# Masked target attention: every stage by halves of a window, masking moved to GpSimd, load order changed

**Profiler page.** One profiled execution on the slowest core, in us unless ns is written; L12 is line 12 of the kernel. 1 busy time (PEld: TensorE's weight loads), 2 busy tenths in 40 slices (PEclk: granted clock), 3 DMA queues, 4 the chain that ended last, 5 costly groups with the idle time before them and its releaser, 6 DMA issues.

```text
span 272.3 us, 9111 instructions
## 1 busy us (share of the span) xinstructions
PE 222.4 (82%) x3912; PEld 116.7 (43%) x3912; DVE 246.7 (91%) x198; ACT 76.0 (28%) x191; POOL 52.7 (19%) x83
## 2 busy tenths in 40 slices
PE   2578788989788795988789697888969697888996
PEld 1113434535344452544345353434435353434664
DVE  0689799999999999999999999999999999999950
ACT  4003602314051512305051411405140330504231
POOL 5000022040402204040310404040120404022040
PEclk9999997999999999999999999999999999999998
DMA  7999999999999999999999999999999999999402
GB/s 261 437 425 423 427 424 424 427 418 425 426 427 427 427 423 423 431 425 427 429 423 421 425 432 427 429 423 421 425 431 431 421 427 423 427 429 425 180 2 77
DMA packets 11387, 107.92 MB, mean 396 GB/s; under 512 B 1392, under 2 KB 2800, under 8 KB 3312
## 3 DMA queue, kind: packets, MB, share of 16 engines
q1 hardware_dynamic: 11088, 107.22, 93.5%
q10 hardware_dynamic: 288, 0.55, 0.6%
HBM read 107.24 MB, written 0.52 MB: 396 GB/s over the span
## 4 chain that ended last, share of the span: by engine, by line
issue 65%; POOL 17%; DMA 10%; PE 4%; DVE 1%; SPq 1%; POOLq 1%; ACT 0%
DMA hist<-history 10%; POOL sums L165 7%; POOL sums L169 5%; POOL sums L171 3%; PE ps_c L393 2%; POOL sums L173 2%; DVE turned L293 1%; PE ps_score L383 1%; POOL picked L177 0%; PE ps_out L462 0%; PE ps_turn L450 0%; POOLq L181 0%; SPq L120 0%; SPq L112 0%; POOLq L166 0%
## 5 line engine op out<-in xcount | busy, mean ns | idle before, releaser
L293 DVE STREAM_TRANSPOSE turned<-hist 128x3072 f32<-128x3072 f32 x62 | 208.3, 3360 | 7.7 <-DMA hist<-history 4.8
L383 PE MATMUL ps_score<-hist,g_cols 128*32 128x400 f32 x1024 | 104.0, 526 | 42.0 <-DMA hist<-history 42.0
L393 PE MATMUL ps_c<-turned,w_all 128*32 128x256 f32 x1536 | 89.0, 379 | 0.5 <-ACT w_all L211 0.5
L393 PEld LDWEIGHTS ps_c<-turned,w_all 128*32 128x32 f32 x1536 | 50.4, 110 | 39.8 <-issue 11.6
L383 PEld LDWEIGHTS ps_score<-hist,g_cols 128*32 128x32 f32 x1024 | 28.1, 112 | 89.4 <-DMA hist<-history 55.8
L165 POOL TENSOR_TENSOR sums<-sums,const 128x640 f32<-128x640 f32 x15 | 18.9, 1258 | 205.9 <-ACT sums L227 205.9
L211 ACT COPY w_all<-ps_at 32x448 f32<-32x448 f32 x60 | 31.4, 523 | 70.5 <-PE ps_at L420 70.0
L227 ACT COPY sums<-ps_c 128x320 f32<-128x320 f32 x32 | 13.6, 426 | 97.4 <-PE ps_c L408 97.4
L302 DVE STREAM_TRANSPOSE turned_rest<-hist 128x128 f32<-128x128 f32 x64 | 17.2, 269 | 0.0
L420 PEld LDWEIGHTS ps_at<-const,att 128*32 128x32 f32 x720 | 12.5, 114 | 7.6 <-DVE att_rest L326 5.1
L204 ACT ACTIVATE msk_own<-msk,const 128x200 f32 (+1 forms) x32 | 13.1, 455 | 7.0 <-DMA msk<-mask 6.6
(11 more groups left out here) (49 smaller groups left out, 70.0 us busy)
## 6 DMA issues: line engine op xcount, KB each, us to landing
hist<-history SPq DMA_DIRECT2D x63, 1600.0 KB, 11.4
hist<-history SPq DMA_DIRECT2D x2, 800.0 KB, 6.1
msk<-mask SPq DMA_DIRECT2D x8, 200.0 KB, 10.6
out<-outs SPq DMA_DIRECT2D x1, 480.0 KB, 2.5
tgt_t<-target_t ACTq DMA_DIRECT2D x1, 448.0 KB, 3.9
w_s<-weights SPq DMA_DIRECT2D x1, 128.0 KB, 2.6
const<-consts ACTq DMA_DIRECT2D x1, 86.0 KB, 2.8
tgt_t<-target_t SPq DMA_DIRECT2D x1, 64.0 KB, 3.7
```

Of the source, the lines that this page charges most:

```text
L293: nc.vector.transpose(turned[:, p * STEPS + s].rearrange("p n j c -> p n (j c)"), hist[:, s].rearrange("p t r l -> p (t r) l")[:, :, 0:MAI ...
L383: op = nc.tensor.matmul(ps[t * COLS:(t + 1) * COLS, 0:2 * L], g_cols[:, p, t, s, q, :], hist[:, s, t, 2 * q:2 * q + 2].rearrange("p i l -> ...
L393: nc.tensor.matmul(ps_c[u][t * COLS:(t + 1) * COLS, 0:CU], w_all[:, j, t, u].rearrange("p g r -> p (g r)"), turned[:, slots, t * PAIRS:(t ...
```

**Old kernel.**

- median of 3 runs: 275.09 us (274.39 to 275.23)
- the profiled execution's own time: 274.12 us
- its span in the trace: 272.3 us
- PE busy: 222.4 us (82%)
- DVE busy: 246.7 us (91%)
- ACT busy: 76.0 us (28%)
- POOL busy: 52.7 us (19%)
- DMA: 107.92 MB, mean 396 GB/s over the span
- history queue: 93.5% of 16 engines' span

**Computes.**

```python
Q = target_item @ W_q
K = jnp.einsum('bld,da->bla', history_sequence, W_k)
V = jnp.einsum('bld,da->bla', history_sequence, W_v)
scores = jnp.einsum('ba,bla->bl', Q, K) / SCALE      # SCALE = sqrt(128)
scores = scores * mask[:, 0, :]
attention = relu(scores)
out = jnp.einsum('bl,bla->ba', attention, V)
out = out @ W_o + target_item
```

**Change tried.**

- The history has eight buffers instead of four, and a buffer is loaded again when the sums of its half window are done. The transposed history has four slots instead of eight, so a transpose waits for the sums of the same half of the window before.
- The scores of each half window go to a bank of their own, with one element of 200 columns in a matmul instead of two.
- ScalarE reads the scores of a half to SBUF and converts the mask to float; GpSimd multiplies the two. Relu is applied by ScalarE when it places the weights. VectorE keeps the transposes and the addition of the target.
- TensorE turns weights and sums by half windows in all windows. The order of its work in a window is changed, and all six products for g come ahead of the first score. The first window begins with an empty half (zeros) in place of a half of a window before it.
- In the load queue the first half step of history comes first, then weights and the first targets, then the second half step. ScalarE issues the loads of the constants and of the remaining targets after its first copy.

```diff
-        hist = sb("hist", [P, STEPS, TILES, PAIRS, L])
-        turned = sb("turned", [P, 2 * STEPS, TILES * PAIRS, JS, SQ])
+        hist = sb("hist", [P, 2 * STEPS, TILES, PAIRS, L])
+        turned = sb("turned", [P, STEPS, TILES * PAIRS, JS, SQ])
...
 # sync (load queue)
-            sp.dma_start(w_s[:]..., weights).then_inc(weights_loaded, 16)
-            sp.dma_start(tgt_t[:, 0:FIRST], target_t[:, 0:FIRST]).then_inc(tgt_first_loaded, 16)
+            for h, arrived in ((0, first_loaded), (1, loaded[0][0])):
+                sp.dma_start(hist[:, 0, 2 * h:2 * h + 2]..., history[0, :, h * n:(h + 1) * n]).then_inc(arrived, 16)
+                if h == 0:
+                    sp.dma_start(w_s[:]..., weights).then_inc(weights_loaded, 16)
+                    sp.dma_start(tgt_t[:, 0:FIRST], target_t[:, 0:FIRST]).then_inc(tgt_first_loaded, 16)
+            for s in range(1, 2 * STEPS):
+                load(s, s // STEPS, s % STEPS)
+                if s == 1:
+                    load_masks(0)
...
-                    sp.wait_ge(scored, free)
-                    sp.wait_ge(rest_done, free)
-                    load(chunk, s)
+                    if s % 2 == 0:
+                        used = value((w - 2) * 2 + s // 2 + 2)
+                        sp.wait_ge(ctx_done, used)
+                    load(chunk, p, s)
...
 # gpsimd
+            def attend(w, u):
+                pool.wait_ge(raw_read, 2 * w + u + 1)
+                pool.wait_ge(msk_rest_made, w + 1)
+                pool.wait_ge(at_done, 2 * w + u + 1)
+                nc.gpsimd.tensor_tensor(att[:, L:L + SQ]..., rest, msk_rest[:]..., ALU.mult)
+                nc.gpsimd.tensor_tensor(att[:, 0:L], raw[:, u], msk_f[:], ALU.mult).then_inc(att_ready, 1)
...
+            def window(w):
+                spread_rest(w)
+                attend(w, 0)
+                pick_sums(w - 1)
+                attend(w, 1)
...
 # scalar
+            def read_scores(w, u):
+                act.wait_ge(scored, w * STEPS + 2 * u + 2)
+                nc.scalar.copy(raw[:, u], ps_score[u][:, 0:L]).then_inc(raw_read, 1)
...
             def window(w, p, pair):
-                place_weights(w - 1)
-                read_csum(w - 2)
-                if not isinstance(w, int) or w < WINDOWS - 1:
+                place_weights(w - 1, 1)
+                place_mask(w, pair)
+                if not isinstance(w, int) or 0 < w < WINDOWS - 1:
                     place_g(w + 1, 1 - p)
-                place_mask(w, pair)
-                read_sums(w - 1, 0)
+                read_scores(w, 0)
                 read_sums(w - 1, 1)
+                place_weights(w, 0)
+                read_csum(w - 1)
+                read_scores(w, 1)
+                read_sums(w, 0)
...
 # vector
-                ge(dve, ctx_done, 2 * (w - 2) + s // 2 + 1)
+                ge(dve, ctx_done, 2 * w + s // 2)
...
-            def attend_scores(w, ps):
-                nc.vector.tensor_tensor(masked[:]..., ps[:, 0:2 * L], msk_own[:]..., ALU.mult)
-                nc.vector.tensor_tensor(att[:], masked[:, 0, :], masked[:, 1, :], ALU.max)
-                nc.vector.tensor_tensor(att_rest[:]..., rest, own, ALU.mult)
...
 # tensor
-            def window(w, p):
-                score(w, p, 0)
-                turn_weights(w - 1)
-                turn_picked(w - 2)
-                score(w, p, 1)
-                sum_first(w - 1, 1 - p, 0)
-                sum_second(w - 1, 1 - p, 0)
-                product(w - 2)
-                score(w, p, 2)
-                sum_first(w - 1, 1 - p, 1)
-                sum_second(w - 1, 1 - p, 1)
-                score(w, p, 3)
+            def window(k, p):
+                w = k * 2 + p
+                turn_weights(w - 1, 1)
+                score(k, p, 0)
+                sum_first(w - 1, 1)
+                score(k, p, 1)
+                sum_second(w - 1, 1)
+                turn_weights(w, 0)
+                score(k, p, 2)
+                sum_first(w, 0)
+                turn_picked(w - 1)
+                score(k, p, 3)
+                sum_second(w, 0)
+                product(w - 1)
...
             find_g(0, ps_at, 0, FIRST)
             find_g(1, ps_turn, 0, FIRST)
-            for s in range(3):
-                score(0, 0, s)
             pe.wait_ge(tgt_rest_loaded, 16)
...
             last = WINDOWS - 1
+            turn_weights(last, 1)
+            turn_sums(last, 0)
+            sum_first(last, 1)
+            sum_second(last, 1)
+            turn_sums(last, 1)
+            pe.wait_ge(out_ready, last)
+            product(last)
```

More of the change, by code:

```diff
@@ L25 @@
 SU = CU + 2 * SQ
+STEP = TILES * PAIRS * L
 HALF = P // 2
@@ L29 @@
 REMAIN = (B // 2 - FIRST) // 2
[L31 removed]
+C_ID, C_OWN, C_PICK, C_END = 0, 128, 160, 170
 def attention_kernel(nc, target_t, history, mask, weights, consts, out):
@@ L74, in attention_kernel @@
         ident = const[:, C_ID:C_ID + P]
-        loaded, first_loaded = [sem(f"hist_loaded{s}") for s in range(STEPS)], sem("first_loaded")
+        loaded = [[sem(f"hist_loaded{p}{s}") for s in range(STEPS)] for p in range(2)]
+        first_loaded = sem("first_loaded")
         weights_loaded, const_loaded = sem("weights_loaded"), sem("const_loaded")
@@ L83, in attention_kernel @@
         g_placed = sem("g_placed")
[L84 to L86 removed]
+        scored, raw_read = sem("scored"), sem("raw_read")
+        msk_placed, msk_rest_made = sem("msk_placed"), sem("msk_rest_made")
+        att_ready = sem("att_ready")
         turned_done, rest_done = sem("turned_done"), sem("rest_done")
         at_done, w_placed = sem("at_done"), sem("w_placed")
[L89 to L91 removed]
+        ctx_done = sem("ctx_done")
+        sums_read, picked_done = sem("sums_read"), sem("picked_done")
         csum_done, csum_read = sem("csum_done"), sem("csum_read")
[L93 removed]
+        product_done = sem("product_done")
+        own_done, halved, quartered, paired = (sem(n) for n in ("own_done", "halved", "quartered", "paired"))
+        out_ready = sem("out_ready")
         def ge(eng, s, value):
@@ L104, in value, with load @@
                 return x if isinstance(x, int) else sp.snap(x)
-            def load(chunk, s):
-                sp.dma_start(hist[:, s].rearrange("p t r l -> p (t r l)"),
-                             history[bass.ds(chunk, 1)].rearrange("o p n -> (o p) n")).then_inc(loaded[s], 16)
+            def load(chunk, p, s):
+                sp.dma_start(hist[:, p * STEPS + s].rearrange("p t r l -> p (t r l)"),
+                             history[bass.ds(chunk, 1)].rearrange("o p n -> (o p) n")).then_inc(loaded[p][s], 16)
             def load_masks(k):
@@ L113, in load_masks @@
                              mask[bass.ds(k, 1)].rearrange("o p n -> (o p) n")).then_inc(msk_loaded, 16)
-            sp.dma_start(w_s[:].rearrange("a k d -> a (k d)"), weights).then_inc(weights_loaded, 16)
-            sp.dma_start(tgt_t[:, 0:FIRST], target_t[:, 0:FIRST]).then_inc(tgt_first_loaded, 16)
-            half = TILES // 2 * PAIRS * L
-            for h, arrived in ((0, first_loaded), (1, loaded[0])):
+            n = STEP // 2
+            for h, arrived in ((0, first_loaded), (1, loaded[0][0])):
@@ L120, in _ @@
                 sp.dma_start(hist[:, 0, 2 * h:2 * h + 2].rearrange("p t r l -> p (t r l)"),
[L121 to L127, removed]
+                             history[0, :, h * n:(h + 1) * n]).then_inc(arrived, 16)
+                if h == 0:
+                    sp.dma_start(w_s[:].rearrange("a k d -> a (k d)"), weights).then_inc(weights_loaded, 16)
+                    sp.dma_start(tgt_t[:, 0:FIRST], target_t[:, 0:FIRST]).then_inc(tgt_first_loaded, 16)
@@ L128, in window @@
+            for s in range(1, 2 * STEPS):
+                load(s, s // STEPS, s % STEPS)
+                if s == 1:
+                    load_masks(0)
+            def window(w, p, masks=None):
+                if masks is not None:
+                    pair, placed = value(masks), value(w - 1)
+                    sp.wait_ge(msk_placed, placed)
+                    load_masks(pair)
                 for s in range(STEPS):
[L129 to L133, removed]
@@ L147, in _ @@
+                    load(chunk, p, s)
+            with sp.Fori(1, WINDOWS // 2) as k:
+                window(k * 2, 0, k)
+                window(k * 2 + 1, 1)
             sp.wait_ge(out_ready, WINDOWS - 1)
-            sp.dma_start(out[:, 0:B // 2 - HALF], outs[:, 0:B // 2 - HALF]).then_inc(out_stored, 16)
+            sp.dma_start(out[:, 0:B // 2 - HALF], tgt_t[:, 0:B // 2 - HALF]).then_inc(out_stored, 16)
             sp.wait_ge(out_ready, WINDOWS)
-            sp.dma_start(out[:, B // 2 - HALF:], outs[:, B // 2 - HALF:]).then_inc(out_stored, 16)
+            sp.dma_start(out[:, B // 2 - HALF:], tgt_t[:, B // 2 - HALF:]).then_inc(out_stored, 16)
@@ L177, in pick_sums @@
                 nc.gpsimd.tensor_tensor(picked[:], flat[:, 0:n], flat[:, 4 * n:5 * n], ALU.add).then_inc(picked_done, 1)
```

(179 more changed lines are left out.)

111 lines of the change are left out of this document (38 added, 73 removed).

**Forecast.** The prediction took history loads, ending near 254.8 us, as the bound; an 8.4 us chain to 263.2 and 5.1 us to the end gave a span of 268.3 instead of 272.3 us. Likeliest time 271.2 us, range 267.5 to 276.5.

**Outcome.** Slower: a run takes 0.85% more time than it did.

| | before | after |
|---|---|---|
| median | 274.9 us | 277.23 us (276.21 to 278.28, 8 runs) |
| ratio to before | 1 | 1.0085, 95% interval 1.0064 to 1.0107 |
| profiled span | 272.3 us | 275.7 us |
| PE / DVE / ACT / POOL busy | 222.4 / 246.7 / 76.0 / 52.7 us | 236.2 / 234.1 / 93.5 / 85.2 us |

What follows compares the result with a forecast made beforehand.

Steps and rivals of the forecast that it cites:

- the change moves no byte less, so 254.8 us stays: End of the history loads: expected to stay near 254.8 us, leaving only the 17.5 us behind it to win.
- The start's debt: Start of the run: PE waits for all small inputs and early scores take 2.89 us, so it begins several us behind.
- strongest way to the other side: Whole run: hand-overs take about 15.6 us a window, the early 6 us debt stays, time 277.5 us; slower had chance 0.22.
- The hand-overs: Each window: PE, ScalarE and GpSimd passing work on, about 14.6 us against 15.4 us of loading.
- its chain: Behind the last landing: score, reading, masking, turning, copying and sums, 8.4 us, to 263.2 us; then 5.1 us to the end.
- VectorE came late to the last step of before: End of the run before the change: maskings among VectorE's transposes delay it; the last score runs at 256.85 us.
- the forecast 268.3 us: Whole run: predicted span after the change, instead of 272.3 us, 4 us less.
- the forecast of 271.2 us: Whole run: likeliest time, range 267.5 to 276.5 us; faster by over 0.3% had chance 0.70.

**Why the prediction was wrong.**

**The step that failed: "the change moves no byte less, so 254.8 us stays".** The forecast took the end of the loads as fixed, because the load queue had always been full. It had been full because buffers came back in time, and the change touched just that: a buffer now comes back when its half window is summed. The loads faded at 259.9 us instead of 254.8 us. Of these 5 us, 4.2 were lost between 34 and 69 us, where the rate fell to 338 to 388 GB/s from 425. The rest was lost in the first 9 us, in which 2.25 MB were loaded instead of 2.74 MB.

**The main cause is the late load of the remaining targets.** In the changed kernel ScalarE issues that load behind its first copy, which waits for a clearing of 3.5 us; it is issued at 5.0 us instead of 1.2, behind loads of five steps of history instead of none, it lands at 15.3 us, and every score now waits for it. The first score runs at 20.9 us instead of 9.1, the first buffer is given back at 37.1 us, when the eight loads queued at the start have run out. With ScalarE's two loads (the constants and these targets) alone issued first, as before the change, the kernel took 271.93 us instead of 277.23 us and the dip was gone. With weights and first targets alone put back ahead of the history it took 276.26 us and the dip stayed. With the late start kept, but each buffer given back once it is scored and transposed, it took 273.48 us without the dip: it takes both, the late start and the late return of buffers.

**The start's debt was mis-sized.** The forecast spoke of "several us" for the start and of 6 us in its strongest way to the other side. The first score came 11.8 us later. The diff shows ScalarE's loads behind the copy, but the forecast did not cost the clearing of a doubled tile, nor the wait behind a queue filled at once: before the change the same 448 KB landed in 3.9 us with no history issued ahead of them, now in 10.4 us. The trace shows what these 10.4 us held. The DMA view of the kernel after (queue, packets, MB, share of 16 engines; q1 is SyncE's load queue, q10 ScalarE's), from 5 to 8.5 us, from 8.5 to 11.5 us and from 12 to 14.5 us:

```profile
q1 hardware_dynamic: 248, 1.06, 88.8%
...
q1 hardware_dynamic: 100, 1.21, 94.5%
q10 hardware_dynamic: 80, 0.05, 5.7%
...
q1 hardware_dynamic: 181, 0.64, 62.4%
q10 hardware_dynamic: 175, 0.47, 46.6%
```

ScalarE's queue moved nothing until 8.6 us; issued first, it moved its first packet 1.3 us after the issue. Then came the 85 KB of constants, which stand ahead of the targets in the queue, until 12.8 us; the rows of the targets ran from 11.8 to 14.4 us. The Trainium skill (DMA: Bandwidth & Descriptors, "Queues, rings and completion order") says that each DMA engine goes in turn between the queues that have work, one packet at a time. From 8.5 to 11.5 us the trace agrees with that: 80 packets of ScalarE's queue beside 100 of SyncE's, but 0.05 MB beside 1.21 MB, for a packet of constants is a row of 0.7 KB and one of history a row of 12.5 KB. So turns by packets give a queue of short rows few bytes. Why ScalarE's queue moved nothing before 8.6 us stays open.

**The hand-overs were right.** The sum of 14.6 us a window (its terms were not given) was measured as 14.57 us while TensorE was catching up. The forecast let the debt be paid within half of the windows; the chain of waits of the kernel after goes over from TensorE to the loads at about 150 us, after some nine of sixteen windows:

```profile
147.49 1.29 PE ps_c L380 x24
149.62 18.98 DMA hist<-history
```

The slower way that the forecast named, hand-overs of 15.6 us and a debt that stays until the end, did not happen; that its 277.5 us lie near the measured 277.23 us is chance. What the debt cost came to the end by way of the loads, not of TensorE.

**The end of the run was right in its chain and wrong where it starts.** The forecast put the last landing where the rate of the loads ends, at 254.8 us, and behind it 8.4 us from the last score to the end of the last sums and 5.1 us from there to the end, 13.5 us together, 4 us less than the 17.5 us of before. It held that VectorE came late to the last step of before. The timeline of the kernel after:

```profile
261.83 0.43 PE L417 MATMUL ps_turn<-const,picked 128*64 128x128 f32 x2 [0.33 <-POOL picked L203]
...
262.34 1.56 PE L372 MATMUL ps_score<-hist,g_cols 128*32 128x200 f32 x32
...
266.56 1.43 ACT L245 ACTIVATE w_all<-ps_at 32x224 f32<-32x224 f32 x4 [0.76 <-PE ps_at L407]
...
268.13 2.80 PE L380 MATMUL ps_c<-turned,w_all 128*32 128x256 f32 x48 [0.93 <-ACT w_all L245]
270.72 0.32 PE L396 MATMUL ps_c<-turned_rest,w_all 128*32 128x64 f32 x8
...
273.85 0.35 SPq L156 DMA_DIRECT2D out<-tgt_t  x1
```

From 262.34 to 271.04 us are 8.7 us, and 4.7 us remain, 13.4 us together, as forecast. But the last score starts 2.4 us after the loads fade, not at once. The chain of waits of the kernel after says what released it, and the DMA view of the kernel before, from 244 to 246 us, has the load of its last step, issued at 244.8 us:

```profile
243.03 19.27 DMA hist<-history
...
262.34 1.56 PE ps_score L372 x32
```
```profile
hist<-history SPq DMA_DIRECT2D x1, 1600.0 KB, 11.6
```

After the change the last step landed at 262.30 us; its sixteen counts, one for each DMA engine, came between 259.7 and 262.3 us. TensorE had finished turning the picked sums at 262.26 us, so the work ahead of that score did not hold it up. Before the change the sixteen counts came between 254.6 and 256.5 us. The Trainium skill (same page, "Why a DMA increments its semaphore by 16 and not by 1") says that a load counts as landed only when each of its engines has finished. The trace agrees: the last score starts 0.04 us after the sixteenth count.

So the last step of before was complete at 256.5 us and not at 254.8 us. Its last score, at 256.85 us, was 0.4 us late and not 2 us, and 1.7 of the 4 us were not there to be won by relieving VectorE. From the last landing to the end were 15.8 us before, 13.4 us now, and 13.5 us in the kernel with the small loads early, where the last step landed at 256.6 us: the end was shortened by 2.4 us. With the small loads early the restructuring by halves is a gain of 1.1%. Its span of 270.1 us is 1.8 us over the forecast 268.3 us, and the late landing accounts for that. That its time of 271.93 us is still close to the forecast of 271.2 us is luck in part: the forecast took 4 us off the median, 275.09 us, but the span of before belongs to an execution of 274.12 us.

**What to carry to other kernels.**

A load rate that has been constant is not a constant: when a change alters who gives a buffer back, follow the first round through the buffers and compare the time of the first return with the time at which the loads in flight run out. Issue the small loads that gate the first work before anything else on their engine, and not behind a copy that waits for a clearing: that cost 5.3 us here. Count the end of the loads from the landing of the last one, not from where the rate falls: 256.5 against 254.8 us in the kernel before. To tell a late start from a slow loop, look at the period of one window in mid-run against its load time: 14.57 against 15.4 us here said that the loop was sound.

**What the runs showed that was not expected.**

A deeper load queue raised the time from issue to landing of a step from 11.4 us to 16.2 us (21.5 us where buffers came back earliest) and left the rate at 425 GB/s. It helped nothing in the steady part. What the small load of the remaining targets paid went by what was issued ahead of it, with the same eight buffers: it landed in 3.7 us with no history ahead (small loads, weights and first targets all early), in 6.3 us with half a step ahead (small loads alone early) and in 10.4 us with five steps ahead.

Between 5 and 6 us of the changed kernel the DMA engines were 0.84 busy at 156 GB/s; with the small loads issued early the same microsecond showed 1.05 at 406 GB/s. What kept the engines busy at so low a rate was not tried by itself.
